# Experts with streamed stationary weights, and attention with the value product one unit later

## What was changed

- Experts: w1 (and wg) no longer lie in SBUF whole. For each slot tile the SyncE queue fetches the 128x512 part of its expert into one of three buffers. That part is the stationary operand in four pieces, and the transposed tile the moving one, so the hidden values come out already transposed.
- The biases b1 and bg are loaded with the hidden index on partitions; GpSimd copies those of a tile's expert into a small buffer. ScalarE adds them in its Relu or Gelu; in layer 1 VectorE adds b1 and multiplies in one operation. The hidden values go straight into hT, with four instructions to a tile, each with its own signal. The stage is unrolled.
- Attention: the value product of unit n-1 stands where that of unit n stood, and its scaled add and the moments with it. It has two result banks; the scores have two banks instead of four.

```diff
-        w1a = sf("w1a", [P, E * F])
         w2a = sf("w2a", [P, E * F])
-        b1a = sf("b1a", [P, E * F])
+        c1a = sf("c1a", [P, 1, E, FT])
         b2a = sf("b2a", [P, E * D])
         route(nc, top, chain, bank, a, X, C, V, wr0, br0, mv, st6, var, rstd, tmp, plan_i, expert_i, slots[0], s_fill, 16 * len(fills), keyvals, gone,
-              [(w1a, "w1a"), (w2a, "w2a"), (b1a, "b1a"), (b2a, "b2a")], s_ffn0)
-        experts(nc, top, chain, bank, 0, X, C, (w1a, w2a, b1a, b2a, None, None), expert_i, slots[0], byrow[0], s_ffn0, 64, None, s_out)
+              [(w2a[:, :], a["w2a"]), (b2a[:, :], a["b2a"].partition_broadcast(P)), (c1a[:, 0, :, :], columns(a["b1a"]))], s_ffn0)
+        experts(nc, top, bank, 0, X, C, a, w2a, c1a, b2a, expert_i, slots[0], byrow[0], s_ffn0, 48, None, s_out, chain)
...
-            for t, name in ffn_loads:
-                src = a[name]
-                if len(src.shape) == 1:
-                    src = src.partition_broadcast(P)
-                sp.dma_start(t[:, :], src).then_inc(s_ffn, 16)
+            for t, src in ffn_loads:
+                sp.dma_start(t, src, allow_slow_non_contiguous=len(t.shape) == 3).then_inc(s_ffn, 16)
...
+            e = Table(sp, expert_i, E - 1, "spe")
+            at = Table(sp, start_i, slots.shape[0] - P, "sps") if start_i is not None else None
+            for i in range(NT):
+                if i % 4 == 0:
+                    e.fetch(i)
+                    if at is not None:
+                        at.fetch(i)
+                if i >= XS:
+                    sp.wait_ge(s_xt, i - XS + 1)
+                    sp.wait_ge(s_take, i - XS + 1)
+                row = at[i] if at is not None else i * P
+                src = slots[bass.ds(row, P), :] if at is not None else slots[row:row + P, :]
+                sp.dma_start(xs[i % XS][:, :], src).then_inc(s_xs[i % XS], 16)
+                if gated:
+                    if i >= WS:
+                        sp.wait_ge(s_g, i - WS + 1)
+                    sp.dma_start(wgs[i % WS][:, :], a["wgb"][:, bass.ds(e[i] * F, F)]).then_inc(s_wg[i % WS], 16)
+                if i >= WS:
+                    sp.wait_ge(s_h, i - WS + 1)
+                sp.dma_start(w1s[i % WS][:, :], a["w1b" if gated else "w1a"][:, bass.ds(e[i] * F, F)]).then_inc(s_w1[i % WS], 16)
...
-            def hidden(i, k, e):
-                if inside(i):
-                    pe.wait_ge(s_xT, i + 2)
-                    pe.wait_ge(s_hs, i + 1)
-                    pe.matmul(BH[k % 2][:, :], xT[k % 2][:, :], w1[:, bass.ds(e * F, F)], start=True, stop=True).then_inc(s_h, 1)
...
+            e = Table(pe, expert_i, E - 1, "pe")
+            def turn(i):
+                if i >= NT:
+                    return
+                pe.wait_ge(s_xs[i % XS], 16 * (i // XS) + 16)
+                if i:
+                    pe.wait_ge(s_xT, i)
+                pe.transpose(BX[:, 0:P], xs[i % XS][:, 0:D], ident).then_inc(s_xt, 1)
+            def hidden_gate(i):
+                if i >= NT:
+                    return
+                pe.wait_ge(s_wg[i % WS], 16 * (i // WS) + 16)
+                pe.wait_ge(s_xT, i + 1)
+                if i >= 2:
+                    pe.wait_ge(s_ge, FT * (i - 1))
+                for t in range(FT):
+                    last = pe.matmul(BG[i % 2][:, t * P:(t + 1) * P], wgs[i % WS][:, t * P:(t + 1) * P], xT[i % 2][:, :],
+                                     start=True, stop=True)
+                last.then_inc(s_g, 1)
+            def hidden(i):
+                if i >= NT:
+                    return
+                pe.wait_ge(s_w1[i % WS], 16 * (i // WS) + 16)
+                pe.wait_ge(s_xT, i + 1)
+                if i >= 2:
+                    pe.wait_ge(s_hT, FT * (i - 1))
+                for t in range(FT):
+                    last = pe.matmul(BH[i % 2][:, t * P:(t + 1) * P], w1s[i % WS][:, t * P:(t + 1) * P], xT[i % 2][:, :],
+                                     start=True, stop=True)
+                last.then_inc(s_h, 1)
+            def result(i):
+                if i >= 2:
+                    pe.wait_ge(s_yb, i - 1)
+                for t in range(FT):
+                    pe.wait_ge(s_hT, FT * i + t + 1)
+                    last = pe.matmul(BY[i % 2][:, 0:D], hT[i % 2][:, t * P:(t + 1) * P], w2[:, bass.ds(e[i] * F + t * D, D)],
+                                     start=(t == 0), stop=(t == FT - 1))
+                last.then_inc(s_y, 1)
+            turn(0)
+            turn(1)
+            if gated:
+                hidden_gate(0)
+            hidden(0)
+            e.fetch(0)
+            pe.wait_ge(s_w, w_count)
+            for i in range(NT):
                 if gated:
...
-            def body(i, k, e):
-                if gated:
-                    hidden_gate(i + 1, (k + 1) % 4, e[2])
-                    turn(i + 2, (k + 2) % 4)
-                    result(i - 1, (k - 1) % 4, e[0])
-                    turn_hidden(i, k)
-                    hidden(i + 1, (k + 1) % 4, e[2])
-                else:
-                    hidden(i + 1, (k + 1) % 4, e[2])
-                    turn(i + 2, (k + 2) % 4)
-                    result(i - 1, (k - 1) % 4, e[0])
-                    turn_hidden(i, k)
...
+                    hidden_gate(i + 1)
+                hidden(i + 1)
+                if i % 4 == 3:
+                    e.fetch(i + 1)
+                turn(i + 2)
+                result(i)
...
+            def turned(i):
+                if i >= NT:
+                    return
+                act.wait_ge(s_xt, i + 1)
+                if i >= 2:
+                    act.wait_ge(s_h, i - 1)
+                act.activation(xT[i % 2][:, :], BX[:, 0:P], ACT.Copy).then_inc(s_xT, 1)
+            def gelu(i):
+                act.wait_ge(s_pick, i + 1)
+                if i >= 2:
+                    act.wait_ge(s_hT, FT * (i - 1))
+                act.wait_ge(s_g, i + 1)
+                for t in range(FT):
+                    act.activation(hg[i % 2][:, t * P:(t + 1) * P], BG[i % 2][:, t * P:(t + 1) * P], ACT.Gelu,
+                                   bias=pick[i % 4][:, FT + t:FT + t + 1]).then_inc(s_ge, 1)
+            def relu(i):
+                act.wait_ge(s_pick, i + 1)
+                if i >= 2:
+                    act.wait_ge(s_y, i - 1)
+                act.wait_ge(s_h, i + 1)
+                for t in range(FT):
+                    act.activation(hT[i % 2][:, t * P:(t + 1) * P], BH[i % 2][:, t * P:(t + 1) * P], ACT.Relu,
+                                   bias=pick[i % 4][:, t:t + 1]).then_inc(s_hT, 1)
+            turned(0)
+            turned(1)
+            for i in range(NT):
+                if gated:
+                    gelu(i)
+                else:
+                    relu(i)
+                turned(i + 2)
...
+            def product(i):
+                dve.wait_ge(s_pick, i + 1)
+                if i >= 2:
+                    dve.wait_ge(s_y, i - 1)
+                dve.wait_ge(s_h, i + 1)
+                for t in range(FT):
+                    dve.wait_ge(s_ge, FT * i + t + 1)
+                    dve.scalar_tensor_tensor(hT[i % 2][:, t * P:(t + 1) * P], BH[i % 2][:, t * P:(t + 1) * P],
+                                             pick[i % 4][:, t:t + 1], hg[i % 2][:, t * P:(t + 1) * P],
+                                             ALU.add, ALU.mult).then_inc(s_hT, 1)
+            def result(i):
+                if i >= 4:
+                    dve.wait_ge(s_sc[i % 4], 16 * (i // 4))
+                dve.wait_ge(s_y, i + 1)
+                dve.tensor_tensor(y[i % 4][:, :], BY[i % 2][:, 0:D], b2[:, bass.ds(e[i] * D, D)], ALU.add).then_inc(s_yb, 1)
+                dve.wait_ge(s_yb, i + 1)
+                dve.wait_ge(s_take, i + 1)
+                dve.tensor_scalar(y[i % 4][:, :], y[i % 4][:, :], gate[:, i:i + 1], None, ALU.mult).then_inc(s_yg, 1)
...
+            def choose(i):
+                if i >= NT:
+                    return
+                if i % 4 == 0:
+                    e.fetch(i)
+                if i >= 4:
+                    pool.wait_ge(s_hT, FT * (i - 3))
+                pool.tensor_copy(pick[i % 4][:, :].rearrange("p (b a t) -> p b a t", a=1, t=FT), bias[:, :, bass.ds(e[i], 1), :]).then_inc(s_pick, 1)
...
-        BS, BT, BO, BR = bank[0:4], bank[4:6], bank[6], bank[7]
+        BS, BT, BO, BR = bank[0:2], bank[4:6], (bank[6], bank[2]), bank[7]
...
-                    pe.wait_ge(s_e, n + 1)
+                    pe.wait_ge(s_e, n + 3)
                     hd = u % HEADS
-                    pe.matmul(BS[u % 4][:, :], xq[u // HEADS][:, :], Kq[:, hd, :], start=True, stop=True).then_inc(s_s, 1)
+                    pe.matmul(BS[u % 2][:, :], xq[u // HEADS][:, :], Kq[:, hd, :], start=True, stop=True).then_inc(s_s, 1)
...
+                def gather(n, u):
+                    pe.wait_ge(s_pt, n + 3)
+                    pe.wait_ge(s_acc, n + 1)
+                    for t in range(KT_N):
```

(205 more changed lines are left out.)

9 lines of the change are left out of this document (2 added, 7 removed).

## What the kernel has to compute

```python
# experts, layer 0 (one expert per token) and layer 1 (two, gated)
h1 = relu(xt @ W1[e] + b1[e]);                     y = (h1 @ W2[e] + b2[e]) * gate
h  = gelu(x @ wg[e].T + bg[e]) * (x @ w1[e].T + b1[e]);  y = (h @ w2[e].T + b2[e]) * gate
# attention, 8 heads of 128, 512 keys
sim  = (q @ k.T) * SCALE; sim = (sim - mean) * 1.5 + mean
attn = softmax(sim);      out = concat_heads(attn @ v) @ Wout + bout
```

## Baseline

| what | us |
|---|---|
| median of 3 runs | 777.9 |
| the profiled execution | 777.8 |
| its span | 775.8 |
| TensorE busy | 662.2 (85%) |
| VectorE busy | 467.2 (60%) |
| ScalarE busy | 324.0 (42%) |
| GpSimd busy | 181.7 (23%) |

### Profiler output for the unedited kernel

The page is one execution under the profiler, slowest core; times in us unless marked ns, Lnnn a source line. Parts: engine busy times, 40 slices in busy tenths (PEclk is TensorE's granted clock), DMA queues, the critical chain, the costliest instruction groups (busy, mean ns, idle before and its releaser), DMA issues. The chain is left out here.

```text
span 775.8 us, 13969 instructions
## 1 busy us (share of the span) xinstructions
PE 662.2 (85%) x4028; PEld 484.5 (62%) x4029; DVE 467.2 (60%) x1521; ACT 324.0 (42%) x754; POOL 181.7 (23%) x309
## 2 busy tenths in 40 slices
PE   4778999989588749999999999999995299899890
PEld 2457999855366526777777777777773156566560
DVE  6595443573244338767675767576767267677673
ACT  2553541046133215555555555555552134343330
POOL 0245711007244400001020202020202223333340
PEclk9898999999799959999999999999998599999996
DMA  8999000081111087000000000000000111111104
GB/s 246 204 195 183 13 2 1 1 352 47 38 47 46 15 326 298 2 1 10 4 11 2 14 0 14 0 15 0 14 0 14 31 28 39 33 32 36 39 21 162
DMA packets 41697, 49.14 MB, mean 63 GB/s; under 512 B 4604, under 2 KB 35841, under 8 KB 40640
## 3 DMA queue, kind: packets, MB, share of 16 engines
q1 hardware_dynamic: 38144, 42.38, 20.9%
q0 software_dynamic: 3520, 6.35, 2.5%
HBM read 29.74 MB, written 19.89 MB: 64 GB/s over the span
## 5 line engine op out<-in xcount | busy, mean ns | idle before, releaser
L1563 PEld LDWEIGHTS bank<-wide,t_PT 128*128 128x128 f32 x1024 | 124.1, 191 | 69.7 <-ACT t_PT L1608 64.4
L1563 PE MATMUL bank<-wide,t_PT 128*128 128x128 f32 x1024 | 145.6, 285 | 1.3 <-DVE X L1771 1.3
L1503 PE MATMUL bank<-wide,t_xq 128*128 128x512 f32 x260 | 135.3, 603 | 0.8 <-POOL t_xq L1468 0.8
L1608 ACT ACTIVATE t_PT<-bank 128x512 f32<-128x512 f32 x128 | 76.4, 597 | 136.0 <-PE bank L1547 136.0
L1627 DVE TENSOR_REDUCE t_nmx<-bank 128x1 f32<-128x512 f32 x130 | 89.5, 689 | 54.4 <-PE bank L1503 51.4
L1353 POOL DMA_INDIRECT byrow<-e_y,e_dst x62 | 60.7, 980 | 132.7 <-DVE e_y L1303 129.0
L1582 ACT ACTIVATE t_Pr<-bank,t_nmx 128x512 f32<-128x512 f32 x129 | 87.9, 682 | 3.6 <-DVE t_nmx L1627 3.6
L1547 PE MATMUL bank<-C,t_Pr 128*128 128x128 f32 x512 | 77.3, 274 | 0.0
L1771 DVE SCALAR_TENSOR_TENSOR X<-bank,t_rec,X 128x128 f32 (+1 forms) x128 | 44.9, 351 | 35.3 <-DVE t_rec L1765 32.9
L1480 POOL DMA_INDIRECT slots<-t_rows,plan_i x28 | 27.0, 963 | 157.1 <-DVE plan_i L1754 150.7
L1547 PEld LDWEIGHTS bank<-C,t_Pr 128*128 128x128 f32 x512 | 60.4, 142 | 1.5 <-ACT t_Pr L1582 1.5
(11 more groups left out here) (276 smaller groups left out, 1083.6 us busy)
## 6 DMA issues: line engine op xcount, KB each, us to landing
slots<-fill SPq DMA_DIRECT2D x10, 1040.0 KB, 17.4
e_xs<-slots SPq DMA_DIRECT2D x62, 65.0 KB, 1.8
w1a<-in_w1a SPq DMA_DIRECT2D x1, 2048.0 KB, 8.6
w2a<-in_w2a SPq DMA_DIRECT2D x1, 2048.0 KB, 13.1
b1a<-in_b1a SPq DMA_DIRECT2D x1, 2048.0 KB, 17.0
u<-in_w1b SPq DMA_DIRECT2D x1, 2048.0 KB, 10.5
ug<-in_wgb SPq DMA_DIRECT2D x1, 2048.0 KB, 15.0
u<-in_w2b SPq DMA_DIRECT2D x1, 2048.0 KB, 19.4
```

What stands on the lines that cost most here:

```text
L1503: pe.matmul(BS[u % 4][:, :], xq[u // HEADS][:, :], Kq[:, hd, :], start=True, stop=True).then_inc(s_s, 1)
L1563: last = pe.matmul(BO[:, 0:D], PT[u % 2][:, t * P:(t + 1) * P], VW[:, u % HEADS, t, :], start=(t == 0), stop=(t == KT_N - 1))
L1608: act.activation(PT[u % 2][:, :], BT[u % 2][:, :], ACT.Copy).then_inc(s_pt, 1)
```

## Expected

The prediction took TensorE at the full clock to bound both changed places; 778 - 16 - 15 - 5 = 742, a little less for biases and adds leaving VectorE, gave 740 us, range 725 to 760.

## On the chip

The edit saved 7.4% of the run time.

The changed kernel takes 720.8 us (median of 4 runs, 718.3 to 722.3) against 777.9 us: ratio 0.926, 95% interval 0.9235 to 0.9289, 57 us faster. The profiled execution took 720.5 us, its span 718.7 us.

The account below looks back on a forecast made before the run.

Parts of the forecast that it names:

- 16 for attention: Attention: 0.13 us saved in each of 128 units, about 16 us.
- 15 for the experts of layer 1: Gated experts: a tile goes from 3.47 to 3.1 us, 0.37 x 39, about 15 us saved.
- 5 for those of layer 0: Layer 0 experts: a tile goes from about 2.4 to about 2.2 us, 0.2 x 23, 5 us saved.
- 2 for smaller things: Biases and adds that leave VectorE: a little less time, taking the sum from 742 to 740 us.
- the weight load in attention that is now hidden: Attention: the value product's first weight load, 0.11 to 0.14 us bare after the copy, can hide behind the scores.
- the transposes that fall away in the experts: Gated experts: four hidden-tile transposes go; gate and hidden take 8 short matmuls each instead of 2 long ones.
- about 0.3 of issue remains: Gated experts: beside 25 matmul slots, some 2.85 us, about 0.3 us of issue stays in each new tile, giving 3.1.
- The step that failed in layer 0: Layer 0 experts: old tile about 2.4 us, from 61 records in 10 us, 15 to a tile; new about 2.2.
- ScalarE's chain: Attention: copy 0.60, exponential 0.68 and readout 0.20 after the transposes, about 2.05 us, next limit under the new 2.15.
- The streamed weights: Experts: 210 GB/s should keep up; strongest way to slower is late landing, adding 60 and 14 us, about 835 us.
- GpSimd in layer 0: Layer 0 experts: GpSimd, with one more copy beside two copies and a 1 us indirect DMA, may bind first.
- The start of layer 0's experts: Layer 0 experts: the bias load in pieces of 4 bytes may delay the start by a microsecond or two.

## Looking back

### Why the direction was right and the size was wrong

The kernel went from 777.9 to 720.8 us, 57 us faster. The prediction had 740 us (725 to 760) from three terms: 16 for attention, 15 for the experts of layer 1, 5 for those of layer 0, and 2 for smaller things. The direction, the places and two of the mechanisms hold: the weight load in attention that is now hidden, and the transposes that fall away in the experts. Both expert terms were far too small, and the time fell below the range.

**The main cause.** The experts gave 44 of the 57 us by the medians and 46.7 by the traces, in two shares that the prediction did not keep apart.

- Waits for register loads, 21 us. Before, TensorE and VectorE loaded the expert numbers of each group of four tiles right ahead of the instruction that used them. That put a gap of 1.1 to 1.5 us into almost every group. With these loads taken out of the kernel before (later tiles then use the expert numbers of the first group), it took 757.0 instead of 777.8 us. Taken out of the changed kernel they change nothing that can be seen (721.1 against 720.8 us). With the loop written out and the loads moved behind queued matmuls, two tiles ahead, the old order of matmuls took 758.2 instead of 776.1 us. The hardware loop is a lesser part: written out, with the loads in their old place, 773.4 instead of 777.8 us.
- Matmul work, about 23 to 25 us. Inside a group a gated tile took 3.16 us and takes 2.79; a tile of layer 0 took 2.30 (2.36 in some stretches) and takes 1.90. That is 0.37 x 39 + 0.40 x 23 = 14 + 9 = 23 us. The four transposes of 0.44 us are gone; in the gated tile gate and hidden each became 0.03 us longer, since eight short matmuls take 0.89 and two long ones 0.86. No run makes this share alone. It is what is left of 44 when 21 are taken away; and from the kernel before without its loads to the changed kernel the two expert stages shrink in the traces from 58.0 and 127.7 to 47.9 and 112.4 us, which is 25. The first and last tiles account for the rest of the 25.

**The step that failed in layer 1.** The prediction took 3.47 us a tile from a window of the kernel before, which holds the gaps, and put the new tile at 2.85 of matmuls plus "about 0.3 of issue remains", with no reason for the 0.3. The issue time was not a price of each tile. It was the gap at each group, 1.1 us or more spread over four tiles, and it went to zero: 2.79 measured, not 3.1. That is 0.31 x 39 = 12 of the 14 us missed there; 2 of the 12 are the slot, 0.11 us instead of up to 0.12 (2.79 instead of 2.85 of matmuls). The other 2 of the 14 lie in the old tile, which by the stage times took about 3.53 us (2.79 + 28.7 / 39) and not 3.47.

**The step that failed in layer 0.** The prediction read 2.4 us a tile from one window of 10 us with 61 matmul records. That window happened to hold only a small part of a gap: TensorE was busy in 9.38 of its 10 us, in its neighbours in about 8.5. The whole stage took 65.8 us for 23 tiles, 2.86 each with its start. It now takes 47.9 us, 18 us less where 5 were predicted. The new tile was put at 2.2 us without a sum and takes 1.90, its 17 short matmul records and nothing more, which is 0.3 x 23 = 7 of the 13 us missed. The other 6 are the old tile, about 2.68 us by the stage times (1.90 + 18.0 / 23) and not 2.4.

**Attention.** The mechanism was right: the load of the value product's first weights lay bare behind ScalarE's copy and is now hidden, 2.19 us a unit for 2.28. With the attention part alone the kernel took 764.8 us. The prediction counted 0.13 us a unit; 0.09 came, since the eight short matmuls of the value product take 0.89 us and not the 0.85 of two long ones. By the traces this is 10 us instead of 16; the timed runs of the part alone say 13 (interval 11 to 15), of which some 2 are the banks. Two result banks in the old order took 775.6 instead of 777.8 us and left the unit at 2.28, so the order carries the shorter unit. ScalarE's chain, which was put just under the new unit, did not become the limit: ScalarE stood idle for 0.92 us before the copy at 472.10, waiting for TensorE. The Trainium skill, "TensorE: Matmul & The Clock Gate", section "Step-by-step: what each phase is for", says that TensorE pulls a weight load ahead of running matmuls; the trace agrees, with the load at 472.33 during scores that began at 471.90.

**What was feared and did not come.** The streamed weights kept up: in layer 1 a part of 256 KB landed 3.1 to 3.2 us after its issue (medians), 231 GB/s flowed in the window from 640 us, and TensorE did not wait for them after the stage's start. GpSimd in layer 0 was busy 7.5 of 10 us and did not bind. The start of layer 0's experts came 0.9 us earlier, not later. The 2 us put down for biases and adds that leave VectorE have no trace of their own: outside the three stretches only 0.6 us went.

### What to carry to other kernels

A load into a register sits in the engine's own order, so put it behind the longest run of queued work that does not need it and a tile or two ahead of its use, on every engine that the path visits: together with written-out loops that gave 18 us here in the old order of matmuls, 4 of them from the loops. When a stage's time per tile is read from a window, compare it with the sum of the tile's own matmuls; the difference belongs to something that occurs at certain tiles, and must be named before one says whether the change keeps it. Making the weights the stationary operand saves the transposes that would follow (0.44 us a tile here), at the price of more and shorter matmuls (0.03 us for each of the two products).

### What the runs showed of the hardware

- Loading six expert numbers into registers held VectorE's queue for 1.53 us where the loop computed the address, and for 0.74 us in the written-out loop; behind queued matmuls, at a fixed address and with four numbers, a load showed no gap on TensorE. The Trainium skill, "DMA: Bandwidth & Descriptors", section "Latency and other measured facts", gives about 600 ns as the floor of a `tensor_load`; both measurements lie above that floor.
- At the full granted clock (1.00), eight float32 matmul records of 128 columns, each with its own weight load, took 0.89 us and two of 512 columns 0.86 us, so four calls with a stationary operand each cost only 0.03 us more here than one call with 512 moving columns.
- Hardware loops of 4 and 8 turns cost nothing that could be seen once the loads in them were gone, but with the loads in place writing the loops out gave 4 us.
